# A macaron layer with routed FFNs: rows fetched three jobs ahead, weights two

### What does this kernel compute?

```python
x = L0_attn_hidden_states                      # [16, 512, 128] f32
x = x + 0.5 * ffn(layernorm(x))
x = x + attn(layernorm(x))                     # 16 heads of 8, relative positions, plus a global term
x = x + 0.5 * ffn(layernorm(x))

def ffn(x):                                    # 8192 tokens, D = 128, F = 256, E = 8, TOP_K = 2
    scores = x @ router                        # [tokens, 8]
    gates = sigmoid(top 2 of scores, -inf elsewhere)
    routed = sum over e of (silu((x * gates[e]) @ w_in[e]) * ((x * gates[e]) @ w_swiglu[e])) @ w_out[e]
    shared = (silu(x @ w_in_shared.T) * (x @ w_swiglu_shared.T)) @ w_out_shared.T
    return shared + routed
```

### What does the change do?

The function that fetched a B job's rows and weights is split in two; the sync engine's loop calls the first for job n + 3 and the second for job n + 2, and begins one iteration earlier. The waits of each transfer stay as they were, and so do the numbers of buffers. The register load of the expert's number moves with the weights.

```diff
-            def load_expert(b):
+            def load_rows(b):
 
                 g = group_of(b)
                 m = b - g * TILES[0]
...
                 at = sp.value_load(where_i[0:1, g, m:m + 1], min_val=0, max_val=E * CAPS[g] + (E - 2) * W)
-                which_e = sp.value_load(which_i[0:1, g, m:m + 1], min_val=0, max_val=E)
                 if b >= RG:
                     sp.wait_ge(turned, POS_B[b - RG] + 1)
                     if not GATHERS:
                         sp.wait_ge(ids_done, b - RG + 1)
                 sp.dma_start(xg[:, b % RG], rows_x[g][bass.ds(at, W)].rearrange("(p c) d -> p c d", p=P)).then_inc(rows_in[b % RG], 16)
+
+            def load_expert(b):
+
+                g = group_of(b)
+                m = b - g * TILES[0]
+                which_e = sp.value_load(which_i[0:1, g, m:m + 1], min_val=0, max_val=E)
                 if b >= RW:
                     sp.wait_ge(out_done, 2 * POS_B[b - RW] + 2)
...
-            for n in range(FIRST_B[0] - 2, JOBS + 4):
+            for n in range(FIRST_B[0] - 3, JOBS + 4):
...
+                if n + 3 < JOBS and not is_a(n + 3):
+                    load_rows(b_of(n + 3))
                 if n + 2 < JOBS and not is_a(n + 2):
                     load_expert(b_of(n + 2))
```

### What does the profiler show before the change?

How to read it: one execution, slowest core, us unless ns; L and a number is a source line. 1 busy time by engine, 2 the same in 40 slices (tenths; PEclk the granted TensorE clock), 3 DMA queues, 4 the chain that set the end, 5 groups by cost and what they waited for, 6 DMA issues and landing times. The chain is left out here.

```text
span 2201.4 us, 47984 instructions
## 1 busy us (share of the span) xinstructions
PE 1963.5 (89%) x15384; PEld 1356.9 (62%) x15384; DVE 1509.1 (69%) x4290; ACT 1420.4 (65%) x2784; POOL 1146.7 (52%) x1582
## 2 busy tenths in 40 slices
PE   4879999769999999999999999999999685879982
PEld 3667787536666656666666666566666564658861
DVE  6987667556777776776676677676775596646673
ACT  3767676446766776677676777676776374657761
POOL 0777217346555655644443444354441077777774
PEclk9999999859999999999999999899999798889996
DMA  5567888589988998988888898789885212677794
GB/s 140 179 210 253 279 265 290 177 219 261 261 238 246 262 256 244 257 243 249 255 250 235 248 262 248 218 256 255 243 251 146 88 46 88 215 220 261 269 329 138
DMA packets 296958, 498.05 MB, mean 226 GB/s; under 512 B 43780, under 2 KB 199556, under 8 KB 296708
## 3 DMA queue, kind: packets, MB, share of 16 engines
q1 hardware_dynamic: 238932, 310.09, 49.6%
q0 software_dynamic: 55040, 183.75, 25.9%
q10 hardware_dynamic: 2736, 1.13, 0.2%
HBM read 252.71 MB, written 214.68 MB: 212 GB/s over the span
## 5 line engine op out<-in xcount | busy, mean ns | idle before, releaser
L1585 DVE CUSTOM_DVE_ANT_0 at_junk<-at_ps_s,at_rel 128x512 bf16<-128x512 f32 x1024 | 664.6, 686 | 205.1 <-PE at_ps_s L1110 183.3
L1298 ACT ACTIVATE at_probs<-at_ps_t 128x512 f32<-128x512 f32 x1024 | 558.1, 598 | 70.6 <-PE at_ps_t L1095 58.3
L1307 ACT COPY at_src<-at_ps_r 128x512 f32<-128x512 f32 x512 | 302.1, 590 | 333.8 <-PE at_ps_r L1126 236.6
L1095 PE MATMUL at_ps_t<-tab_ident,at_rel 128*128 128x128 f32 x2560 | 401.0, 288 | 0.0
L599 POOL DMA_INDIRECT rows_x<-ffn_sent_or_back,rows_index x256 | 269.6, 1053 | 176.4 <-ACT ffn_sent_or_back L551 100.2
L1140 PE MATMUL at_ps_v<-at_probs,at_v 128*32 128x256 f32 x4096 | 333.9, 398 | 0.2 <-ACT at_probs L1298 0.2
L1095 PEld LDWEIGHTS at_ps_t<-tab_ident,at_rel 128*128 128x128 f32 x2560 | 276.7, 143 | 71.1 <-issue 4.2
L1110 PE MATMUL at_ps_s<-at_ks,at_qs 31*128 31x512 f32 x1024 | 315.5, 507 | 5.0 <-DVE at_mx L1585 2.5
L844 DVE TENSOR_TENSOR ffn_h<-ffn_silu,ffn_ps_gate 128x512 f32<-128x512 f32 x248 | 170.1, 686 | 158.2 <-ACT ffn_silu L570 156.9
L1082 PE MATMUL at_ps_t<-at_qs,at_ks 32*128 32x256 f32 x2048 | 276.0, 297 | 2.8 <-ACT at_probs L1298 0.7
L1110 PEld LDWEIGHTS at_ps_s<-at_ks,at_qs 31*128 31x128 f32 x1024 | 122.2, 186 | 248.8 <-DVE at_mx L1585 146.9
(11 more groups left out here) (232 smaller groups left out, 3483.7 us busy)
## 6 DMA issues: line engine op xcount, KB each, us to landing
at_band<-at_src POOLq DMA_DIRECT2D x192, 574.0 KB, 4.5
at_rel<-at_band SPq DMA_DIRECT2D x512, 143.5 KB
ffn_w_expert<-rows_w SPq DMA_DIRECT2D x92, 768.0 KB, 5.4
at_band<-at_src POOLq DMA_DIRECT2D x64, 512.0 KB, 5.3
ffn_xg<-rows_x SPq DMA_DIRECT2D x46, 258.0 KB
ffn_xg<-rows_x SPq DMA_DIRECT2D x46, 256.0 KB, 4.9
rows_y<-ffn_y SPq DMA_DIRECT2D x46, 256.0 KB, 6.2
at_rel<-at_band SPq DMA_DIRECT2D x64, 128.0 KB
```

The source lines that it names most:

```text
L1095: ins = pe.matmul(ps_t[:, i, HALF * n + P * l:HALF * n + P * (l + 1)], rel[:, c % RREL, l, 2 * hp + i, kb * P:(kb + 1) * P], ident[:], sta ...
L1298: act.activation(probs[:, kp, 2 * hp + i].rearrange("p n q -> p (n q)"), ps_t[:, i, :], ACT.Exp).then_inc(exp_done.sem, 1)
L1307: act.copy(src[:, l, 2 * hp:2 * hp + 2, 0:BAND], ps_r[:, :, 0:BAND]).then_inc(qr_out.sem, 1)
L1585: dve.tensor_tensor_reduce(out=junk[:, i, :], in0=ps_s[:, i, :], in1=rel[:, c % RREL, l, h, :], scale=1.0, scalar=-3e38, op0=ALU.add, op1= ...
```

### What were the times without the change?

| | before |
|---|---|
| time, median of 3 runs | 2201.93 us (2193.43 to 2219.38) |
| profiled execution: time, span | 2203.33 us, 2201.4 us |
| TensorE matmul busy | 1963.5 us, 89% |
| VectorE / ScalarE / GpSimd busy | 69% / 65% / 52% |
| granted TensorE clock, mean | 0.941 |
| chain that ended last | GpSimd 11% of the span (rows_t L606 7%, rows_x L599 4%), issue 5%, TensorE 2% |
| rows of B jobs (L313) | 92 transfers, 256 or 258 KB each, 4.9 us from issue to landing (median) |
| weights of B jobs (L318) | 92 transfers, 768 KB each, 5.4 us to landing |
| B jobs of the first phase, 185 to 240 us | TensorE busy 49.31 of 55 us, DMA share 0.91, 297 GB/s |
| the same, 240 to 330 us | TensorE busy 90.00 of 90 us, DMA share 0.82, 264 GB/s |
| the same, 330 to 405 us | TensorE busy 72.03 of 75 us, DMA share 0.90, 292 GB/s |
| B jobs of the second phase, 2030 to 2155 us | TensorE busy 112.37 of 125 us, GpSimd 93.60, DMA share 0.87 |

### What was expected?

TensorE's full time was taken to bound the first FFN phase, GpSimd's back-to-back sending of results the end of the second. 2201.9 - 5 (first phase) - 3 (second) = 2194 us, 0.4% faster, attention untouched; range 2181 to 2206.

### Did it help?

Run time stayed within half a per cent, down by 0.42%.

The kernel after takes 2193.21 us (median of 20 runs, 2185.63 to 2203.72), the kernel before 2201.62 us in the same number of runs (2192.13 to 2219.38): a ratio of 0.9958, 95% interval 0.9939 to 0.9977. In later executions, side by side, the same two kernels gave 0.997 (0.9951 to 0.9989). The profiled execution after took 2191.57 us, its span is 2189.8 us.

The account below looks back on a forecast made before the run.

Parts of the forecast that it names:

- Rows were just in time: First FFN phase: rows have 5.3 us to land against a median 4.9; the change gives about one job more, some 10.
- The size of the first phase: First FFN phase: at most 7.0 us of matmul time in 10 waits for rows goes; 5 us taken.
- Part of the wait would come back ahead of the first product: First FFN phase: weights keep their lead and share transfer engines, so a third of a wait reappears before the first product.
- The moved register load costs nothing: Sync engine's loop: the register load moved behind the row transfer costs it nothing in sum.
- Three microseconds in the second phase: Second FFN phase, near the end: GpSimd waits only 5.1 us for a job's result, the most to return; 3 us taken.
- Slower by weights that land later: Crowded stretches: weights queued behind later rows cost 0.1 us in each of 92 jobs, giving 2211 us; chance of slower 0.04.

Follow-up runs that it names:

- before, again: The kernel before, unchanged, profiled once more to see how far its stages repeat; measured 0.9995 of before (0.9973 to 1.0016).

### Why the total was right, and two of its terms were not

The change makes the kernel 8.4 us faster by the medians (by the ratio 0.42%, interval 0.23 to 0.61%), 8 us had been forecast. The main cause is the first FFN phase: with rows fetched three jobs ahead no job of it waits for its rows, and attention begins at 421.0 us (mean of three profiles with that lead: 423.0, 420.5, 419.6) instead of 428.9 (427.9, 429.8), 7.8 us sooner. The forecast had 5 us there and 3 us in the second phase, where some 1.7 us can be made out.

**Rows were just in time: right.** They had been given 5.3 us against a median landing of 4.9, and 15 of the 16 waits for them came from 185 to 240 us and from 330 to 405 us, at a DMA share of 0.91 and 0.90, and none between, at 0.82. The change gave them 11.6 us in the median, where some 10 had been expected. With the lead every wait for rows but one was gone in both phases, in each kernel that had the lead in that phase. The three buffers sufficed: for one of them the sync engine waited 7.8 us in two waits of this phase, and TensorE waited for no rows.

**The size of the first phase was a mis-sized term.** It had been taken as 7.0 us of matmul waits, less a third: 5 us. The same waits are 13.8 us when read from weight loads. A matmul's record runs on after the next has begun (0.40 us is shown for a product, and the next starts 0.23 us later), so it seems that a late operand eats that overlap first and only the rest shows as matmul idle. In eight profiles the start of attention, less the time for which weight loads stood still for rows, for weights and for VectorE's low part of the turned rows, is 409.7 to 411.6 us, while that time itself runs from 3.1 to 18.7 us: to within 2 us the idle time is the phase's lost time. By it the change took away 13.2 us of waits for rows (mean of two) and brought 5.5 us more of waits for weights (from 1.9 to 7.4, mean of three), net about 7.6 us, against 7.8 us measured. The Trainium skill's "Perfetto Trace Analysis", section "Identifying the Most-Contended Engine", says that matmul busy time is a poor measure of how close a kernel is to roofline, as pipelined matmuls look smaller in the trace, and that the busy share of weight loads is one of the two to use instead. These profiles bear out the preference for weight loads: between 185 and 240 us matmul busy time rose by 1.7 us (49.31 to 50.99), weight-load busy time by 2.6 (38.09 to 40.70).

**Part of the wait would come back ahead of the first product: right, and larger than thought.** A third was taken; it was 5.5 of 13.2 us. The weights kept their lead, 6.7 us from issue to use in the median before and after, and after the change they landed in 6.4 us in the median and 8.8 at worst. They were the next thing to be late: of the ten waits that the profile leaves unnamed, eight have a landing of weights on record, and each ends 0.06 us after it. With a fifth buffer of weights these waits fell from 8.7 to 1.0 us, attention began at 414.7 us, and the whole kernel was 0.71% faster than before (interval 0.48 to 0.94%). It was not run beside the kernel with four buffers, whose 0.42% has an overlapping interval; the start of attention shows the difference more surely. That run also had rings of five instead of six for the hidden activations; the waits it lost name the weights as the cause.

**The moved register load costs nothing: true, but it was more than neutral.** With the order alone changed and rows still two jobs ahead, rows went out 6.5 us ahead of their turn instead of 5.3, in a job of 5.1 us, and attention began at 426.1 us (and 426.5 in another kernel with that order in this phase), 2.6 us sooner than before. So roughly a third of the first phase's gain may be the order and two thirds the lead. The split is rough: two executions of one kernel differ by 2 to 3 us there, and in the second of these two kernels the waits for rows were 13.1 us, no less than the 13.8 and 12.5 before. By time the order alone measured 0.26% faster, with an interval of 0.06 to 0.47%, which is wide enough for either size; times alone would not tell it from the whole change.

**Three microseconds in the second phase: taken too large.** It was argued that GpSimd, which scatters results back to back, waited 5.1 us for them near the end, and that earlier rows would return part. That was read from one execution. In it GpSimd stood idle 60.2 us between scatters; in another of the same kernel 56.0 us, with TensorE waiting for rows much as before (9.0 us beyond the first wait, where the first execution had 11.3), and the results took 238.1 us instead of 244.6. In all four profiles with rows three jobs ahead in this phase GpSimd was idle 56.1 us and no result was late; in the four with two jobs ahead it was 60.2, 56.0, 56.7 and 58.3 us, with waits for a result of up to 3.8 us in three of them. So the lead takes away 1.7 us on average, an estimate from four profiles on each side. The length of the stretch agrees (241.1 against 239.4 us in the mean) but cannot show it, as two executions of one kernel were 6.5 us apart. Nor can the time: with the lead in the second phase alone the kernel measured 0.9994 of before (0.9973 to 1.0015). GpSimd's 184 scatters were busy 185.7 us in the first profile, and its own gaps of 0.30 us add 55: that sets the stretch, and TensorE's waits beside it cost nothing unless a result comes late by them.

**Slower by weights that land later: not what happened.** From 185 to 405 us weights landed in 5.7 and 6.4 us in the two profiles of the kernel before (medians), and in 6.4, 5.9 and 6.1 us in the three with rows three jobs ahead; in the crowded part, 185 to 240 us, it was 7.2 and 6.6 against 7.2 to 7.4. Weights cost more waits with the lead although they land about as fast: it seems that a job that had waited for its rows had given its weights that time too. The price set on this, 0.1 us in each of 92 jobs with no wait won, would have made 2211 us, a time outside of the prediction's own range of 2181 to 2206.

The mechanism was right; that the sum came within half a microsecond was luck, as one term was 2.8 us too small and the other by 1 to 3 us too large.

### What carries over to other kernels?

Before paying for an earlier fetch, list every operand that the same instruction stream needs and how long ahead each is issued: taking the wait from one can hand it to the next, here from 256 KB of rows to 768 KB of weights. With the lead for rows attention began 7.8 us sooner, with more lead for both 14.2 us. Read what TensorE loses from the idle time of its weight loads. And take the stages from two executions of each kernel before a difference of 5 us is put down to a change; a stretch that another engine paces gives back only what made that engine late, here about 1.7 us where TensorE lost 9 to 11 us of waits.

### What did the runs show that was not expected?

Attention, identical in all eight profiles, took from 1292.6 us (two jobs ahead in the new order) to 1311.1 us (before, again) from its begin to that of the second FFN phase, a difference of twice the effect of the change. It goes with the granted TensorE clock. By the clock records of the traces TensorE had the lower of its two levels, 1.2 GHz, for 133.0 and 126.7 us of attention in the two profiles of the kernel before and for 98.6 to 116.5 us in the other six; the shortest two attentions, 1292.6 and 1296.7 us, had 101.3 and 98.6. Nothing shows that the change raises the clock: where both kernels ran once more side by side its mean was 0.944 over 35 executions of the kernel before and 0.943 over 12 of the kernel after. But the total time of one profiled execution must not be set against that of another: 12 executions of the kernel after ran from 2179.64 us, at a mean clock of 0.950, to 2207.49 us, at 0.935.

With the fifth weight buffer the transfers moved 334 GB/s between 185 and 240 us at a DMA share of 0.96, where the kernel before moved 297 at 0.91 and the kernel after 313 at 0.95. The crowded stretch had room left; when the transfers were issued had held it back.
